# An attention and look-up-table block on eight cores: value weights in four more raw buffers, ordered first loads, 128-column score products

## The chip, the cores and the metric

The kernel runs as one program on the 8 cores of one Trainium2 chip. No core talks to another: each has its own share of the output rows. The metric is the device time of the slowest core, in microseconds (us). The engines of a core have their own instruction streams and meet only in semaphores: TensorE (PE) multiplies into the eight PSUM banks, VectorE (DVE), ScalarE (ACT) and GpSimd (POOL) work on elements, and SyncE (SP) only issues DMAs in this kernel before the change.

## What is computed

Four sequences of 512 tokens of width 1024 go through one transformer layer: layer norm, 32 causal heads of width 32, a projection, a residual, and then a second layer norm with a feed-forward weight that is stored as bit planes and a table of 16 values per output row.

```python
q = (x @ Wq.T + bq);  k = (x @ Wk.T + bk);  v = (x @ Wv.T + bv)      # 32 heads of 32
att = softmax(where(causal, q @ k.T / sqrt(32), -inf))
x = x + (att @ v) @ Wo.T + bo                                        # x here after its layer norm inside
w = take_along_axis(lut4, idx_of_4_bit_planes)                       # 1024 x 1024
x = x + layernorm(x) @ w.T + fbias     # rows with a norm over 64 take an 8-bit table instead
```

## The kernel before

Each core takes one sequence and two of its four tiles of 128 tokens as queries; it needs keys and values of all four tiles. The loads, conversions and products are written out by hand, engine by engine, and the order of the code is the order on each engine.

**Weights.** The weights come as chunks of 128 x 1024 floats, numbered by `n`: 0 and 1 are the first query and key group (Q0, K0), 2 to 9 the eight value chunks (V), from 10 the query and key chunks of the other seven groups (10 is Q1, 11 is K1), then output projection and feed-forward weight. A chunk is loaded raw (`load_w`, L399, on SP), rounded to the short float format fp32r by ACT (`split_hi`, L600, into `w_hi`), and the rest is computed as a second fp32r tile (`split_lo`, L368, L375, into `w_lo`) by POOL or DVE (`by_vector`, L130: DVE has chunks 2 to 11, POOL 0, 1 and 12). A product is then three fp32r products: high by high, high by low, low by high. There are two raw buffers (`RAW_RING`), so the load of chunk `n` waits for `split_lo(n - 2)`, and three of `w_hi` and `w_lo` (`RING`), so `split_hi(n)` waits until PE has used chunk `n - 3`.

**Start.** SP issues x tile 0, four constant rows, x1, chunk 0, x2, x3, chunk 1, small loads, chunk 2 and so on, without waiting until chunk 2 (L433 to L446). DVE takes statistics of each x tile (`x_statistics`), POOL makes 1/sqrt(variance) in six small steps (`rstd`, L502), DVE normalizes (`normalize`, L766), PE transposes (`turn_x`, L1159), ACT and DVE split the result into `xT_hi` and `xT_lo` (`x_hi`, `x_lows`). PE then runs Q0 (`project`), transposes tiles 2 and 3, runs K0, and the V stage (`value_step`, L1171): all eight PSUM banks are sums over the eight chunks.

**Between.** Behind the V stage ACT copies the eight banks to `values` (L671, in the order `EVACUATE`), and Q1 can start in the first bank that is free. `v_copied` counts the copies.

**Dequantizing.** All along DVE rebuilds the feed-forward weight: for each of eight output blocks `o` twelve steps (`dequantize`, L790): masks from bit planes and selects (`copy_predicated`, L802) between eight `leaf` tiles, that ACT (L635), POOL (L519) and for a few DVE (L807) compute. `leaves_of_chunk` says beside which chunk a leaf stands on ACT and POOL.

**Slots.** One head is one slot `s`, 32 of them. PE runs `scores(s + 1)`, transposes the negative row maxima of `s` (`fill` of kind "max", L1141, POOL makes them at L532 and L534), runs 12 steps of the next group's projection, every second slot `attend` (L1128), and `scores_turned(s)` (L1111): four products keys x queries of 128 x 256 with a row of minus the maximum in the stack, plus two masks. ACT takes the exponential (L709, L710). Of the keys' tiles 1 and 3 only the second query tile is used, so L710 takes half of their columns. Projections end with slot 22; the output and feed-forward products follow.

```python
            for n in range(2, 6):
                load_w(n)
            stack(0)                   # waits until K0 is split
                for place, tile in enumerate((0, 2, 1, 3)):
                    pe.matmul(st_ps[:, place * QN:(place + 1) * QN], ks[:, tile * P:(tile + 1) * P], qs,
                        mm = pe.transpose(tr_ps[0:ROWS, t * P:(t + 1) * P], max_cols[index % 2][:, t, :].bitcast(F32),
                                          ident[:, :])
```

## Time and profile before

| | |
|---|---|
| median of three runs | 329.18 us (327.51 to 329.98) |
| the profiled execution | 328.78 us |
| its slowest core, first to last instruction | 326.9 us; the others 322.0 to 326.5 |
| PE busy / DVE / ACT / POOL | 83% / 72% / 51% / 43% of the span |
| mean granted TensorE clock of that core | 0.949 |

The profile is one execution, on the slowest core. A busy PE is PE with a product in flight, and products overlap, so the distance from one start to the next says more than a duration. `x16` counts instructions; "[1.35 <-DVE ...]" behind a row is the time that the engine stood still before it, and what ended that.

### The profile page before, as it was taken

To read this page: it belongs to the slowest core of one execution; us is meant where nothing else is said; L and a number is where in the kernel's file an instruction comes from. 1 tells how busy PE (TensorE), PEld (TensorE's weight loads), DVE (VectorE), ACT (ScalarE), POOL (GpSimd) and SP (SyncE) were. 2 spreads that over 40 slices of the span, in tenths; PEclk is the share of its full clock that TensorE was granted. 3 is DMA by queue.
4 is the path that set the end of the run, shared out by engine and by line. 5 is a ranking of instruction groups with operands and counts; after the bars stand their busy time and mean duration, and the time that the engine had idled before them with its cause. 6 is when DMAs were issued, how large, how long until landed. Compare 5 with 4: busy or idle time off the path is not lost.

```text
span 326.9 us, 4466 instructions; the slowest of 8 cores (322.0 to 326.9 us)
## 1 busy us (share of the span) xinstructions
PE 270.6 (83%) x1593; PEld 210.1 (64%) x1593; DVE 233.9 (72%) x301; ACT 167.6 (51%) x249; POOL 140.0 (43%) x166
## 2 busy tenths in 40 slices
PE   0389999994978999998998799887787697759993
PEld 0379887873957777775876578664554375537872
DVE  1867979956997578976759578978968258777441
ACT  1225584364625686557656749388532735152610
...
GB/s 184 228 128 29 155 173 118 135 25 109 74 64 144 130 104 178 0 134 150 56 159 60 121 162 8 139 128 117 174 191 245 0 0 1 2 0 0 2 28 106
DMA packets 16386, 32.42 MB, mean 99 GB/s; under 512 B 7652, under 2 KB 7652, under 8 KB 16360
## 3 DMA queue, kind: packets, MB, share of 16 engines
...
q8 instruction: 15, 0.25, 0.4%
q14 instruction: 11, 0.09, 0.1%
...
## 4 chain that ended last, share of the span: by engine, by line
PE 30%; DVE 12%; POOL 10%; ACT 7%; issue 6%; SPq 2%; DMA 2%; DVEq 0%; POOLq 0%; ACTq 0%
PE score_ps L1215 5%; PE pv_ps L1128 5%; PE k_ps L1079 4%; POOL look L519 3%; POOL max_cols L532 3%; PE q_ps L1079 3%; PE st_ps L1111 3%; SPq L419 2%; POOL w_lo L375 2%; DVE look L802 2%; PE q_ps L1215 2%; ACT look L635 2%; DVE row_max L788 2%; DVE w_lo L375 2%; PE k_ps L1215 2%
## 5 line engine op out<-in xcount | busy, mean ns | idle before, releaser
L519 POOL TENSOR_SCALAR look<-low_bit,lut_diff,lut 128x1024 f32<-128x1024 f32 x30 | 49.0, 1637 | 59.1 <-DVE look L802 33.2
L532 POOL TENSOR_SCALAR max_cols<-row_max 128x2 fp32r<-128x2 f32 x32 | 28.1, 877 | 61.1 <-DVE row_max L788 61.1
L802 DVE COPY_PREDICATED look<-masks,look 128x1024 int32<-128x1024 uint16 x32 | 45.0, 1406 | 11.1 <-POOL look L519 9.5
L609 ACT ACTIVATE w_hi<-w_raw 128x1024 fp32r<-128x1024 f32 x29 | 30.6, 1060 | 22.0 <-DMA w_raw<-w_chunks 18.9
L802 DVE COPY_PREDICATED ffn_w<-masks,look 128x1024 int32<-128x1024 uint16 x24 | 38.1, 1587 | 0.6
L635 ACT ACTIVATE look<-low_bit,lut,lut_diff 128x1024 f32<-128x1024 f32 x22 | 27.2, 1238 | 5.3 <-DVE ffn_w L802 5.1
L815 DVE TENSOR_TENSOR masks<-words,places 128x1024 uint16<-128x1024 uint16 x32 | 29.2, 928 | 0.1
L787 DVE TENSOR_REDUCE row_max<-score_ps 128x1 f32<-128x256 f32 x32 | 13.4, 420 | 21.8 <-PE score_ps L1100 21.6
L1079 PE MATMUL k_ps<-xT_hi,w_hi 128*128 128x512 f32 (+1 forms) x72 | 28.8, 400 | 0.0
L709 ACT ACTIVATE probs<-st_ps 128x512 f32<-128x512 f32 x32 | 19.1, 598 | 18.6 <-PE st_ps L1114 17.8
L1079 PE MATMUL q_ps<-xT_hi,w_hi 128*128 128x256 f32 x64 | 22.4, 350 | 7.6 <-ACT values L671 4.5
L1128 PE MATMUL pv_ps<-probs,values 128*33 128x256 f32 (+1 forms) x256 | 27.6, 364 | 1.2 <-ACT probs L710 1.2
L375 POOL TENSOR_TENSOR w_lo<-w_raw,w_hi 128x1024 fp32r<-128x1024 f32 x10 | 24.8, 2476 | 8.7 <-ACT w_hi L609 8.7
L375 DVE TENSOR_TENSOR w_lo<-w_raw,w_hi 128x1024 fp32r<-128x1024 f32 x19 | 23.2, 1219 | 5.8 <-ACT w_hi L609 5.8
L1079 PE MATMUL k_ps<-xT_lo,w_hi 128*128 128x512 f32 (+1 forms) x72 | 26.6, 369 | 0.0
L1079 PE MATMUL k_ps<-xT_hi,w_lo 128*128 128x512 f32 (+1 forms) x72 | 26.6, 369 | 0.0
L1128 PEld LDWEIGHTS pv_ps<-probs,values 128*33 128x33 f32 x256 | 14.8, 122 | 13.5 <-issue 6.2
L1111 PE MATMUL st_ps<-stack 100*128 100x256 f32 x128 | 23.5, 307 | 0.0
L682 ACT ACTIVATE stack<-tr_ps 4x256 fp32r<-4x256 f32 x32 | 12.0, 377 | 22.1 <-PE tr_ps L1141 21.8
L788 DVE TENSOR_REDUCE row_max<-score_ps 128x1 f32<-128x512 f32 x32 | 21.8, 682 | 0.0
L1079 PEld LDWEIGHTS q_ps<-xT_hi,w_hi 128*128 128x128 f32 x64 | 14.3, 223 | 9.2 <-issue 7.4
L1079 PE MATMUL q_ps<-xT_lo,w_hi 128*128 128x256 f32 x64 | 20.0, 313 | 0.0
(196 smaller groups left out, 684.6 us busy)
## 6 DMA issues: line engine op xcount, KB each, us to landing
...
late<-w_chunks SPq DMA_DIRECT2D x3, 512.0 KB, 16.0
...
```

Of the source, the lines that this page charges most:

```text
L375: eng.tensor_tensor(lo, raw, hi, ALU.subtract).then_inc(w_lo_done[by_vector(n)], 1)
L519: pool.tensor_scalar(look_buffer(o, LEAF_TO[j]).bitcast(F32), low_bit[:, :], lut_diff[:, o, j:j + 1], lut[:, o, 2 * j:2 * j + 1], ALU.mult ...
L532: pool.tensor_scalar(hi, row_max[par][:, :], -1.0, None, ALU.mult).then_inc(neg_max_hi, 1)
L609: act.activation(w_hi[n % RING][:, :], raw_chunk(n), ACT.Copy).then_inc(w_hi_done, 1)
L635: act.activation(look_buffer(o, LEAF_TO[j]).bitcast(F32), low_bit[:, :], ACT.Identity, bias=lut[:, o, 2 * j:2 * j + 1], scale=lut_diff[:, ...
L788: dve.tensor_reduce(row_max[par][:, 1:2], score_ps[:, 512:1024], AXIS.X, ALU.max).then_inc(max_done, 1)
L802: dve.copy_predicated(dst, masks[plane][:, :], src).then_inc(dq_done, 1)
L815: dve.tensor_tensor(masks[plane][:, :].rearrange("p (s h) -> p s h", s=SPAN), halves.unsqueeze(1).to_broadcast([P, SPAN, D // SPAN]), plac ...
L1079: return pe.matmul(proj_bank(n % 2)[:, t0:t1], w[:, kt * P:(kt + 1) * P], xt[:, kt, t0:t1], start=start, stop=(i == STEPS - 1 and t1 == (Q ...
L1111: pe.matmul(st_ps[:, place * QN:(place + 1) * QN], ks[:, tile * P:(tile + 1) * P], qs, start=(place % 2 == 0), stop=False)
L1128: mm = pe.matmul(pv_ps[rows, q0:QN], values[:, tile, 2 * pair + place, :], probs[(2 * pair + place) % PROBS][:, at:at + QN - q0], start=(i ...
L1215: mm = pe.matmul(banks[OUT_BANKS[2 * t + half]], a[:, kt, tokens], w[:, half * 512:(half + 1) * 512], start=(kt == 0 and part == 0), stop= ...
```

## The change

- Value chunks get four raw buffers of their own, `early`, at the address of `attT_hi` and `attT_lo`, which are first written in slot 8. Chunks 2 to 5 load without a wait, and 10 and 11 go into the two old buffers as soon as chunks 0 and 1 are split.
- The first loads wait for each other on SP: chunk 0 for x0, x2 for x1, x3 for chunk 0, chunk 1 for x2.
- The constant rows of the stacks are written by two DMAs from POOL's queue; two ACT copies of 4 x 3072 elements between chunks go, and so does SP's load of those rows.
- POOL's `split_lo(0)` waits until tiles 0 and 1 are normalized, and `split_lo(1)` moves behind the last `rstd` and waits until all four are. DVE's statistics of tile 2 move behind the splits of tiles 0 and 1.
- Leaves of chunk 8 move to 9, those of chunk 10 to 11, and ACT's two of chunk 11 stand behind the first four of the eight copies to `values`.
- `scores_turned` computes only the 128 used columns for key tiles 1 and 3, side by side, so that one exponential of 768 columns replaces two.
- The maxima are turned by a plain fp32r product with an fp32r identity in place of an fp32 transpose.

```diff
+PRODUCTS = ((0, 0, 0), (2, 0, 2 * P), (1, P, 4 * P), (3, P, 5 * P))
+V_RAWS = 4
+def raw_home(n):
+    return RAW_RING + (n - V_CHUNK) % V_RAWS if V_CHUNK <= n < V_CHUNK + KT else n % RAW_RING
-    first = {3: (0, 0, 4), 5: (0, 4, 8), 7: (1, 0, 4), 8: (1, 4, 8), 10: (2, 0, 4)}
+    first = {3: (0, 0, 4), 5: (0, 4, 8), 7: (1, 0, 4), 9: (1, 4, 8), 11: (2, 0, 4)}
...
+            for i in range(2):
+                pool.dma_start(stack_of[i][ROW_MASK:ROWS, :, :],
+                               rows.unsqueeze(1).to_broadcast([ROWS - ROW_MASK, GH, QN + SEQ])).then_inc(rows_set, 16)
             for t in range(TILES):
-                if t >= OWN:
-                    split_lo(pool, t - OWN)
+                if t == OWN:
+                    pool.wait_ge(xn_done, OWN)
+                    split_lo(pool, 0)
                 pool.wait_ge(stats_done, t + 1)
                 rstd(ln_mv[:, t:t + 1, 1], [ln_rs[:, i, t:t + 1] for i in range(4)])
+            pool.wait_ge(xn_done, TILES)
+            split_lo(pool, 1)
...
-                    act.activation(probs[s % PROBS][:, 0:4 * P], st_ps[:, 0:512], ACT.Exp, scale=SCALE)
-                    act.activation(probs[s % PROBS][:, 4 * P:6 * P].rearrange("p (k q) -> p k q", q=P),
-                                   st_ps[:, 512:1024].rearrange("p (k q) -> p k q", q=QN)[:, :, P:QN],
-                                   ACT.Exp, scale=SCALE).then_inc(exp_done, 1)
+                    act.activation(probs[s % PROBS][:, :], st_ps[:, 0:6 * P], ACT.Exp, scale=SCALE)\
+                        .then_inc(exp_done, 1)
...
             x_normalize(0)
-            x_statistics(2)
             x_normalize(1)
             x_lows(0)
             x_lows(1)
+            x_statistics(2)
             x_statistics(3)
...
-                for place, tile in enumerate((0, 2, 1, 3)):
-                    pe.matmul(st_ps[:, place * QN:(place + 1) * QN], ks[:, tile * P:(tile + 1) * P], qs,
-                              start=(place % 2 == 0), stop=False)
+                for tile, q0, at in PRODUCTS:
+                    pe.matmul(st_ps[:, at:at + QN - q0], ks[:, tile * P:(tile + 1) * P], qs[:, q0:QN],
+                              start=(at % 512 == 0), stop=False)
...
-                        mm = pe.transpose(tr_ps[0:ROWS, t * P:(t + 1) * P], max_cols[index % 2][:, t, :].bitcast(F32),
-                                          ident[:, :])
+                        mm = pe.matmul(tr_ps[0:ROWS, t * P:(t + 1) * P], max_cols[index % 2][:, t, :],
+                                       identr[:, :], start=True, stop=True)
```

The first place is the start of SP's queue. Before, nothing waits up to the third chunk (`ffn_w<-x` is an x tile, `w_raw0` holds chunk 0):

```order
L433 DMA ffn_w<-x 128x1024
L435 DMA probs0<-rows 4x768
L437 DMA ffn_w<-x 128x1024
L403 DMA w_raw0<-w_chunks 128x1024
L437 DMA ffn_w<-x 128x1024 x2
L403 DMA w_raw1<-w_chunks 128x1024
L441 DMA bias<-bias_cols 128x24
L409 DMA words0<-qweight 128x4x32
```

Of the change:

```order
L449 DMA ffn_w<-x 128x1024 x2
L418 DMA w_raw0<-w_chunks 128x1024 [waits x_loaded0]
L449 DMA ffn_w<-x 128x1024 [waits x_loaded1]
L458 DMA bias<-bias_cols 128x24
L449 DMA ffn_w<-x 128x1024 [waits w_loaded0]
L418 DMA w_raw1<-w_chunks 128x1024 [waits x_loaded2]
L424 DMA words0<-qweight 128x4x32
```

At most two large loads are under way at a time now. The second place is POOL in the same stretch, of the change (before, each `w_lo` row stood ahead of the six `ln_rs` rows that it now follows, and waited for `w_hi_done` alone):

```order
L390 TENSOR_TENSOR w_lo0<-w_raw0,w_hi0 128x1024 [waits w_hi_done,xn_done]
L531 TENSOR_SCALAR ln_rs<-ln_mv 128x1 [waits stats_done]
L532 TENSOR_TENSOR ln_rs<-ln_rs,neg_half 128x1 [waits rstd_chain]
L536 TENSOR_TENSOR ln_rs<-ln_rs 128x1 [waits rstd_chain]
L390 TENSOR_TENSOR w_lo1<-w_raw1,w_hi1 128x1024 [waits w_hi_done,xn_done]
L583 CAST identb<-ident 128x128
```

K0 needs `w_lo1`, and it is now the last of POOL's works there. The third place is ACT around the end of the V stage, before (`ffn_w<-low_bit` and `look1<-low_bit` are the leaves, `w_hi2<-w_raw1` rounds chunk 11):

```order
L635 ACTIVATE ffn_w<-low_bit,lut,lut_diff 128x1024 [waits dq_done]
L635 ACTIVATE look1<-low_bit,lut,lut_diff 128x1024 [waits dq_done]
L609 ACTIVATE w_hi2<-w_raw1 128x1024 [waits w_loaded1,w_used]
L671 ACTIVATE values<-q_ps 128x16x32 [waits w_used]
L671 ACTIVATE values<-k_ps 128x16x32
L671 ACTIVATE values<-score_ps 128x16x32 x2
L671 ACTIVATE values<-st_ps 128x16x32 x2
```

and of the change:

```order
L640 ACTIVATE w_hi2<-w_raw1 128x1024 [waits w_loaded1,w_used]
L701 ACTIVATE values<-q_ps 128x16x32 [waits w_used]
L701 ACTIVATE values<-k_ps 128x16x32
L701 ACTIVATE values<-score_ps 128x16x32 x2
L666 ACTIVATE ffn_w<-low_bit,lut,lut_diff 128x1024 [waits dq_done]
L666 ACTIVATE look1<-low_bit,lut,lut_diff 128x1024 [waits dq_done]
L701 ACTIVATE values<-st_ps 128x16x32 x2
```

The two leaves have gone from ahead of the rounding of chunk 11 to the middle of the copies.

## Rows read from the trace of the kernel before

**Rows 1.** Windows by stage: length, busy us per engine (instructions), PEclk, DMA share, GB/s

```profile
0.00:18.70 18.70, 3.91 (x16) 3.14 (x16) 9.66 (x16) 5.50 (x7) 9.09 (x31) 1.00 0.78 208
31.00:77.00 46.00, 45.45 (x196) 35.89 (x194) 37.79 (x33) 24.44 (x19) 17.43 (x8) 1.00 0.43 120
77.00:86.00 9.00, 4.49 (x25) 4.25 (x24) 6.01 (x9) 8.15 (x12) 2.74 (x2) 0.81 0.42 74
100.00:216.00 116.00, 107.56 (x773) 84.08 (x773) 85.45 (x124) 73.36 (x126) 63.26 (x66) 0.99 0.44 115
216.00:263.00 47.00, 35.01 (x230) 22.84 (x229) 32.05 (x46) 26.88 (x47) 21.46 (x24) 0.85 0.48 128
293.00:300.00 7.00, 6.08 (x16) 4.63 (x17) 6.09 (x5) 0.00 (x0) 5.58 (x8) 0.52 0.00 0
```

**Rows 2.** Timeline of the start: start us, us, engine, instruction, idle before

```profile
4.02 1.29 DVE L760 BATCH_NORM_STATS2 ln_bn<-ffn_w 128x6 f32<-128x512 f32 x2 [4.02 <-DMA ffn_w<-x]
...
8.39 1.29 DVE L760 BATCH_NORM_STATS2 ln_bn<-ffn_w 128x6 f32<-128x512 f32 x2 [2.85 <-DMA ffn_w<-x]
...
12.38 2.34 POOL L375 TENSOR_TENSOR w_lo<-w_raw,w_hi 128x1024 fp32r<-128x1024 f32 x1
...
13.32 1.94 DVE L766 TENSOR_SCALAR ffn_w<-ffn_w,ln_mv,ln_rs 128x1024 f32<-128x1024 f32 x1
...
18.70 0.58 PE L1079 MATMUL q_ps<-xT_hi,w_hi 128*128 128x256 f32 x1 [1.41 <-DVE xT_lo L772]
...
18.95 2.38 POOL L375 TENSOR_TENSOR w_lo<-w_raw,w_hi 128x1024 fp32r<-128x1024 f32 x1 [1.86 <-ACT w_hi L609]
...
21.41 0.54 POOL L509 TENSOR_SCALAR ln_rs<-ln_mv 128x1 f32<-128x1 f32 x1
...
23.51 0.19 POOL L514 TENSOR_TENSOR ln_rs<-ln_rs 128x1 f32<-128x1 f32 x1
...
23.74 0.81 DVE L766 TENSOR_SCALAR ffn_w<-ffn_w,ln_mv,ln_rs 128x1024 f32<-128x1024 f32 x1 [1.86 <-POOL ln_rs L514]
...
25.49 0.36 PE L1079 MATMUL k_ps<-xT_hi,w_hi 128*128 128x256 f32 x1
```

**Rows 3.** Timeline between the V stage and the first slot

```profile
77.84 1.24 ACT L635 ACTIVATE ffn_w<-low_bit,lut,lut_diff 128x1024 f32<-128x1024 f32 x1 [6.79 <-DVE low_bit L824]
...
81.06 0.57 ACT L671 ACTIVATE values<-q_ps 128x512 f32<-128x512 f32 x1
...
81.78 0.55 PE L1079 MATMUL q_ps<-xT_hi,w_hi 128*128 128x256 f32 x1 [4.51 <-ACT values L671]
...
83.75 1.32 DVE L802 COPY_PREDICATED ffn_w<-masks,look 128x1024 int32<-128x1024 uint16 x1
...
93.57 0.41 DVE L787 TENSOR_REDUCE row_max<-score_ps 128x1 f32<-128x256 f32 x1
...
93.80 0.36 PE L1079 MATMUL q_ps<-xT_hi,w_hi 128*128 128x256 f32 x1 [1.35 <-DVE qk_parts L777]
```

**Rows 4.** Timeline of PE inside slots

```profile
143.46 0.72 PE L1111 MATMUL st_ps<-stack 100*128 100x256 f32 x4
144.02 0.23 PE L1113 MATMUL st_ps<-mask_kq,identb 128*128 128x128 bf16 x1
...
146.88 0.42 PE L1141 MATMUL tr_ps<-ident,max_cols 128*100 128x128 f32 x2 [0.20 <-ACT ffn_w L642]
147.06 0.48 PE L1079 MATMUL k_ps<-xT_hi,w_hi 128*128 128x512 f32 x1
...
148.65 1.50 PE L1128 MATMUL pv_ps<-probs,values 128*33 128x256 f32 x16
150.07 0.73 PE L1111 MATMUL st_ps<-stack 100*128 100x256 f32 x4
```

**Rows 5.** Groups by line and shape: busy us, mean ns | idle us before, releasers

```profile
L709 ACT ACTIVATE probs<-st_ps 128x512 f32<-128x512 f32 x32 | 19.1, 598 | 18.6 <-PE st_ps L1114 17.8
L710 ACT ACTIVATE probs<-st_ps 128x256 f32<-128x256 f32 x32 | 12.1, 379 | 0.0
```

More of the change, by code:

```diff
@@ L53, with raw_uses @@
 RAW_LAST = F_CHUNK - 3
+def raw_home(n):
+    return RAW_RING + (n - V_CHUNK) % V_RAWS if V_CHUNK <= n < V_CHUNK + KT else n % RAW_RING
+def raw_uses(n):
+    return sum(raw_home(i) == raw_home(n) for i in range(n))
 STEPS = 3 * KT
@@ L192, in build @@
         identb = sb("identb", [P, P], BF16)
+        identr = sb("identr", [P, P], F32R)
         mask_qk = sb("mask_qk", [P, P], BF16)
@@ L212, in build @@
         att = [sb(f"att{i}", [P, OWN, P]) for i in range(2)]
+        att_base = (nc.sbuf_base + 31) // 32 * 32
         attT_hi = sb("attT_hi", [P, GROUPS, QN], F32R)
+        early = nc.alloc_sbuf_tensor_at("early", [P, V_RAWS, D], F32, offset=att_base)
         attT_lo = sb("attT_lo", [P, GROUPS, QN], F32R)
+        raws = [w[:, :] for w in w_raw] + [early[:, i] for i in range(V_RAWS)]
         ffn_w = sb("ffn_w", [P, OTILES, KT, P])
@@ L282, in build @@
         words_loaded = [sem(f"words_loaded{i}") for i in range(2)]
-        w_loaded = [sem(f"w_loaded{i}") for i in range(RAW_RING)]
+        w_loaded = [sem(f"w_loaded{i}") for i in range(RAW_RING + V_RAWS)]
         w_last_loaded = [sem(f"w_last_loaded{i}") for i in range(F_CHUNK - RAW_LAST)]
@@ L399, in load_w @@
             def load_w(n):
-                if n >= RAW_RING:
-                    wait_low(sp, n - RAW_RING)
-                sp.dma_start(w_raw[n % RAW_RING][:, :], w_chunks[n]).then_inc(w_loaded[n % RAW_RING], 16)
+                if raw_uses(n):
+                    wait_low(sp, max(i for i in range(n) if raw_home(i) == raw_home(n)))
+                sp.dma_start(raw_chunk(n), w_chunks[n]).then_inc(w_loaded[raw_home(n)], 16)
             def load_words(o):
@@ L431, in load_late, with load_x @@
                     sp.dma_start(raw_chunk(n), w_chunks[n]).then_inc(w_last_loaded[n - RAW_LAST], 16)
-            sp.dma_start(x_in[0], x[0:P, :]).then_inc(x_loaded[0], 16)
-            sp.dma_start(probs[0][0:ROWS - ROW_MASK, :], rows).then_inc(rows_loaded, 16)
-            for t in range(1, TILES):
+            def load_x(t):
                 sp.dma_start(x_in[t], x[t * P:(t + 1) * P, :]).then_inc(x_loaded[t], 16)
-                if t == 1:
-                    load_w(0)
+            load_x(0)
+            load_x(1)
+            sp.wait_ge(x_loaded[0], 16)
+            load_w(0)
+            sp.wait_ge(x_loaded[1], 16)
+            load_x(2)
+            sp.dma_start(bias[:, :, :], bias_cols).then_inc(small_loaded, 16)
+            sp.wait_ge(w_loaded[0], 16)
+            load_x(3)
+            sp.wait_ge(x_loaded[2], 16)
             load_w(1)
-            sp.dma_start(bias[:, :, :], bias_cols).then_inc(small_loaded, 16)
             load_words(0)
@@ L444, in _ @@
             load_words(1)
-            for n in range(2, 6):
+            for n in range(V_CHUNK, V_CHUNK + V_RAWS):
                 load_w(n)
+            for n in range(V_CHUNK + KT, V_CHUNK + KT + RAW_RING):
+                load_w(n)
+            load_w(V_CHUNK + V_RAWS)
             stack(0)
-            load_w(6)
             load_words(2)
-            for n in range(7, QK_CHUNK + 2):
+            for n in range(V_CHUNK + V_RAWS + 1, V_CHUNK + 2 * V_RAWS):
                 load_w(n)
             load_words(3)
-            for n in range(QK_CHUNK + 2, QK_CHUNK + 5):
-                load_w(n)
+            load_w(QK_CHUNK + 4)
             load_words(4)
@@ L655, in _ @@
             for n in range(3, QK_CHUNK + 4):
-                if n in (6, 9):
-                    act.wait_ge(rows_loaded, 16)
-                    act.activation(stack_of[n % 2][ROW_MASK:ROWS, :, :],
-                                   probs[0][0:ROWS - ROW_MASK, :].unsqueeze(1)
-                                   .to_broadcast([ROWS - ROW_MASK, GH, QN + SEQ]), ACT.Copy).then_inc(rows_set, 1)
                 split_hi(n)
                 for o, j in leaves_of_chunk(n):
-                    if leaf_engine(o, j) == BY_SCALAR:
+                    if leaf_engine(o, j) == BY_SCALAR and n < QK_CHUNK + 3:
                         leaf(o, j)
@@ L668, in _ @@
             for b in EVACUATE:
+                if b == EVACUATE[TILES]:
+                    for o, j in leaves_of_chunk(QK_CHUNK + 3):
+                        if leaf_engine(o, j) == BY_SCALAR:
+                            leaf(o, j)
                 tile, half = divmod(b, 2)
@@ L1124, in attend @@
                     pe.wait_ge(pv_copied, pair)
-                for i, (tile, q0, at) in enumerate(((0, 0, 0), (2, 0, 2 * P), (1, P, 4 * P), (3, P, 5 * P))):
+                for i, (tile, q0, at) in enumerate(PRODUCTS):
                     for place in range(2):
```

12 lines of the change are left out of this document (6 added, 6 removed).

## The prediction

> **What bounds the kernel now.** I read the windows by stage first: PE's busy time against the stretch says where a gain on another engine can count. In the V stage PE works 45.45 of 46.00 us, in the slots with projections 107.56 of 116.00 [rows 1]. There only PE's own work, or its idle half microsecond, is worth anything. Three stretches are different: up to 18.70 us PE has 3.91 us of work, from 77 to 86 it has 4.49 of 9, and from 216 on 35.01 of 47 [rows 1]. For the first two the timelines show what ends last.
>
> At the start it is a chain from the x tiles. DVE has statistics of tile 0 at 4.02 and then stands 2.85 us for tile 1, whose statistics start at 8.39. Normalizing tile 1 starts at 13.32 and takes 1.94 beside POOL's `split_lo` (12.38 to 14.72), against 0.81 for a tile without it. Q0 starts at 18.70, 3.4 behind the end of that step. K0 at 25.49 waits for tiles 2 and 3: POOL runs `split_lo(1)` from 18.95, only then the last `rstd` (21.41 to 23.70, so 2.3), and DVE normalizes at 23.74 [rows 2].
>
> Behind the V stage PE stands 4.51 us until Q1 at 81.78, so V ends at 77.27. The copy that frees Q1's bank starts only at 81.06. ACT was in a leaf: it had waited 6.79 us for DVE's `low_bit`, and got it at 77.84 [rows 3]. Then DVE is the late one: from a select at 83.75 to the first maximum of slot 0 at 93.57, 9.8 us, and Q2 still waits 1.35 for DVE's parts of Q1 [rows 3].
>
> **The change, part by part.** The sum is made against the profiled execution, 328.78 us, which is 0.4 under the median shown, 329.18.
>
> *Start.* Chunk 0, x2, x3 and chunk 1 no longer share the DMA engines with x1. Tile 0 came at 4.02 and tile 1 at 8.39 with all of them under way, so tile 1 now comes between these; I take 6.4, near the middle. The statistics need 1.29 and about 0.3 of small work (estimate): 8.0. `rstd` 2.3: 10.3. Normalizing without `split_lo` beside it 0.81: 11.1. Q0 3.4 behind: 14.5 in place of 18.70. But K0 gets less. Statistics of tile 2 now stand behind those splits, 14.5 to 16.0, and of tile 3 to 17.5; the two `rstd` end at 18.3 and 20.6, tile 3 is normalized at 21.4, and `split_lo(1)`, now last, takes its 2.4 to 23.8. K0 at 23.85 in place of 25.49: **-1.6**. If tile 1 comes as late as before (2.0 later) it is 25.85, +0.4; with tile 1 as early as it can be (a second load right behind 4.02, about 5.6) it is -2.4.
>
> The row DMAs on POOL I cost at nothing: POOL's first `rstd` needs statistics that end at about 5.5, and their data is wanted only at the first scores, near 78. If the issue holds POOL beyond 5.5, each microsecond delays Q0 by nearly one, since `rstd(0)` then ends at 7.8 against 8.0 for tile 1's statistics.
>
> *V stage.* Chunks 2 to 5 load without a wait and two ACT copies of rows go. PE can gain only its idle 0.55 there [rows 1]: **-0.5**. The moved leaves stay hidden behind products, as ACT is busy 24.44 of 46 us there [rows 1]; if they did not stay hidden, one costs 1.24 [rows 3].
>
> *Between.* Counting from V's end T: Q1 was at T+4.5, the first maximum at T+16.3. The first four copies no longer stand behind leaves. The first starts at about T+0.25, Q1 at T+0.8, and four copies of 0.57 end at T+2.5. The leaf that DVE's select waits for then takes 1.24, to T+3.75, and 9.8 of DVE work put the first maximum at T+13.55: **-2.75**. PE's own 3.7 is not all kept, because DVE is then the late one: PE was free 10.7 behind Q1's start (93.80 - 1.35 - 81.78), so now at T+11.5 or, at full clock, up to a microsecond sooner, and Q2 waits 2 to 3 us in place of 1.35. If DVE's order lets the parts of Q1 pass ahead of selects, the whole 3.7 is kept; if the leaf needs all eight copies (four more, 2.3), only 0.5 is.
>
> *The clock.* Where PE stood 4.51 us, the granted clock of the stretch fell to 0.81, and at 293 to 300 it is 0.52, that is nearly all of it at the lower level of 1.2 GHz, not 2.4 [rows 1]. The wait before Q2 may bring such a fall where there was none. At 0.81 products take 1/0.81 = 1.235 times as long; over a stretch of 12 us, half of it filled with products, that is 12 x 0.5 x 0.235 = +1.4. The bounds are nothing and that; I take **+0.5**, as the wait is nearer to the 1.35 of before than to 4.51.
>
> *Slots.* Of four score products, which start 0.14 apart (0.56 for four, [rows 4]), two have half the columns. Bounds: nothing, if the stationary side sets the 0.14; -0.07 each, if the columns do. I take half, -0.07 for a slot. In the 23 slots with projections PE is busy 93% of the time, so -0.07 x 23 x 0.93 = -1.5; in the last nine the scores stand in the chain of exponentials, -0.6. The maxima's two transposes take 0.18 [rows 4]; as fp32r products of as many columns I take no change (bounds -0.09, half, to +0.29, below). One exponential: the step from 256 to 512 columns costs 598 - 379 = 219 ns [rows 5], so 768 columns take 817 in place of two starts of 598 and 379. These overlap in part, so bounds are 0 and -0.16. ACT is hidden behind PE while there are projections; it counts only in the last nine slots, where I take -0.05 x 9 = -0.5. Together **-2.6**.
>
> For the score products the Trainium skill ("TensorE: Matmul & The Clock Gate", section Back-to-back issue gap) gives 56 ns for 128 and 109 for 256 columns at full clock. The row has 0.14 for 256, so the row and the page differ, and the row decides. By the page's step of 53 ns for each product the slot term would be about -3.7 and the time 321.1.
>
> *Sum.* -1.6 - 0.5 - 2.75 + 0.5 - 2.6 = -6.95: 321.8 for an execution like the profiled one, and with the 0.4 to the median **322.2 us**.
>
> **Rivals.**
>
> *Short fp32r products are slow (slower than before).* No fp32r product before has under 256 columns: all are 256 or 512 [rows 2, 3, 4], and the change brings in four of 128 for each slot, two scores and two maxima. What a 128-column product costs here is seen only for fp32: `attend` has four of 256 and four of 128 columns in 1.42 us [rows 4], twelve units of 0.118, with only 33 of the array's columns each and two heads in different columns of it. One that fills the array costs from 0.118 to twice that, 0.237. If fp32r below 256 falls to that pace, a slot gets 2 x (0.237 - 0.14) + 2 x (0.237 - 0.09) = +0.49, and 32 slots at about 0.95 are +15. In place of the -2.1 of the scores that gives 322.2 + 2.1 + 15 = 339; with 0.118 it is no loss. The point from which it decides is where slots give back the other terms: -4.85 over 30 slots, +0.16 a slot. For it: the 256-wide form computes halves that nobody uses, and the fp32 form of the transposes shows that the fp32r data was there to use. Against it: fp32r at 512 columns keeps one pace with that at 256 (0.23 and 0.14), and nothing in the trace shows a step.
>
> *The gains are given back.* Tile 1 comes as late as before, and `split_lo(1)` at the end eats what is left: start 0. The hole before Q2 takes +1.4 of clock. Slots give a quarter, -0.7. With -0.5 and -2.75: about -2.5, so 326.6; with only -0.5 between, 328.9. For it: K0 now stands 2.4 behind the last normalization, where it was 0.9, and the DMA engines carried 208 GB/s before at a share of 0.78 [rows 1], so what the first loads gain, the later lose. Against it: 4.51 us of standing PE is plain, and its cause is moved.
>
> A part of that rival could come from the POOL queue: if its row DMAs are slow to issue while DVE works, `rstd(0)` is late by up to one DVE step of 1.29 [rows 2], +1.3. The Trainium skill ("SBUF — State Buffer", section SBUF: two separate sides) tells of such a thing, a DMA issued from GpSimd that waits while DVE holds their shared port; before has no large DMA on POOL, so no row bears on it.
>
> *More is gained.* DVE's chain gets shorter by all of PE's 3.7, x1 lands at 5.6, and the scores give 0.14 a slot: 328.78 - 2.4 - 0.5 - 3.7 - 4.7 + 0.4 = 317.9 or lower.
>
> **How the numbers follow.** The forecast has 0.57 (its own range 318.5 to 325.5), the gains given back 0.20 (325.5 to 330), slow short products 0.18 (331 to 341), more gain 0.05 (below 318.5). A range from 317.5 to 330 takes in the first two and some of the last, and leaves out about 0.2. A measurement of this kernel can tell about 1% from no change: 325.9 and 332.5. Faster by more: 0.57, the 0.05 and a part of the 0.20, together 0.65. Slower by more: nearly all of the slow products, 0.17. Between: 0.18.
>
> **What the profile would show.** Start: tile 1's statistics near 6.4, Q0 near 14.5, K0 near 23.9 with `w_lo` of chunk 1 as its releaser. V stage without idle. Q1 within 1 us of V's end, copies ahead of the leaf, the first maximum near T+13.5, and a wait of 2 to 3 us before Q2 with a lower granted clock beside it. Slots: the four score products of the first of [rows 4] in 0.42 to 0.56 before the mask, the two maxima within 0.18, the exponential near 0.82. The forecast is wrong if K0 is not earlier than 25, if the four score products with the maxima take over 0.9 in place of 0.74, or if the first maximum stays at T+16.

## The result, and the profile after

The changed kernel takes 326.33 us (median of 17 runs, 323.95 to 329.85), the kernel before beside it 329.61. The ratio is 0.9922, 95% interval 0.9899 to 0.9946: faster by 2.6 us by the ratio, 3.3 by the medians, where 6.95 were forecast. The ratio leaves out executions in which one die ran longer at a lower clock. The profile of the changed kernel is that of core 4, span 323.2 us; the mean of the eight spans is 321.2 us, and 324.3 before.

Windows by stage of the changed kernel (columns as in [rows 1]):

```profile
0.00:18.70 18.70, 4.36 (x18) 3.59 (x19) 7.56 (x13) 4.73 (x6) 8.67 (x27) 1.00 0.80 182
31.00:77.00 46.00, 45.99 (x208) 37.16 (x208) 37.26 (x33) 19.72 (x18) 18.33 (x8) 1.00 0.27 76
77.00:86.00 9.00, 8.22 (x50) 6.84 (x49) 8.80 (x10) 7.30 (x12) 4.78 (x3) 1.00 0.37 114
86.00:100.00 14.00, 9.45 (x51) 8.33 (x50) 13.84 (x15) 3.37 (x5) 5.95 (x4) 0.76 0.24 69
100.00:216.00 116.00, 107.31 (x781) 84.72 (x780) 85.83 (x126) 73.87 (x108) 63.06 (x66) 0.99 0.44 115
216.00:263.00 47.00, 37.52 (x236) 27.21 (x237) 32.42 (x49) 26.40 (x38) 21.38 (x24) 0.82 0.47 127
```

V has no idle time left (45.99 of 46.00), and the hole behind it is nearly closed: 8.22 us of PE in 77 to 86. A new one stands at 86 to 100, with the granted clock at 0.76. The start is not better.

Timeline of its start:

```profile
2.21 1.38 POOL L572 DMA_DIRECT2D stack<-rows  x2
5.98 1.29 DVE L788 BATCH_NORM_STATS2 ln_bn<-ffn_w 128x6 f32<-128x512 f32 x2 [5.98 <-DMA ffn_w<-x]
...
9.93 1.29 DVE L788 BATCH_NORM_STATS2 ln_bn<-ffn_w 128x6 f32<-128x512 f32 x2 [2.42 <-DMA ffn_w<-x]
...
14.00 0.81 DVE L794 TENSOR_SCALAR ffn_w<-ffn_w,ln_mv,ln_rs 128x1024 f32<-128x1024 f32 x1 [1.86 <-POOL ln_rs L536]
...
18.25 0.58 PE L1107 MATMUL q_ps<-xT_hi,w_hi 128*128 128x256 f32 x1 [1.41 <-DVE xT_lo L800]
...
25.24 2.36 POOL L390 TENSOR_TENSOR w_lo<-w_raw,w_hi 128x1024 fp32r<-128x1024 f32 x1 [0.93 <-DVE ffn_w L794]
...
27.66 0.39 PE L1107 MATMUL k_ps<-xT_hi,w_hi 128*128 128x256 f32 x1 [1.35 <-POOL w_lo L390]
```

Against [rows 2] both tiles come later, 5.98 and 9.93 (in the mean of the cores 5.19 in place of 4.53 and 8.87 in place of 8.02). Normalizing tile 1 does take 0.81 and Q0 follows 4.25 behind its start, but K0 now waits for `w_lo`. Between V and the slots:

```profile
77.76 0.69 DVE L852 TENSOR_SCALAR low_bit<-masks 128x1024 f32<-128x1024 uint16 x1
...
78.56 4.77 POOL L541 TENSOR_SCALAR look<-low_bit,lut_diff,lut 128x1024 f32<-128x1024 f32 x2 [6.77 <-DVE low_bit L852]
78.70 0.60 ACT L701 ACTIVATE values<-q_ps 128x512 f32<-128x512 f32 x1 [4.53 <-PE tr_ps L1204]
79.44 0.36 PE L1107 MATMUL q_ps<-xT_hi,w_hi 128*128 128x256 f32 x1 [0.78 <-ACT values L701]
...
80.11 2.13 DVE L843 TENSOR_TENSOR masks<-words,places 128x1024 uint16<-128x1024 uint16 x2
...
80.62 1.26 ACT L666 ACTIVATE ffn_w<-low_bit,lut,lut_diff 128x1024 f32<-128x1024 f32 x1
...
82.37 2.15 DVE L830 COPY_PREDICATED ffn_w<-masks,look 128x1024 int32<-128x1024 uint16 x1
...
92.98 0.41 DVE L815 TENSOR_REDUCE row_max<-score_ps 128x1 f32<-128x256 f32 x1
93.21 0.55 PE L1107 MATMUL q_ps<-xT_hi,w_hi 128*128 128x256 f32 x1 [4.55 <-DVE qk_parts L805]
```

The copies stand ahead of the leaves and Q1 waits 0.78 in place of 4.51 [rows 3]. But DVE's way to the first maximum is the longer one, and PE stands 4.55 us in front of Q2. The hole has moved. The kernel before had these rows in the same place:

```profile
77.90 2.74 POOL L519 TENSOR_SCALAR look<-low_bit,lut_diff,lut 128x1024 f32<-128x1024 f32 x2 [9.17 <-DVE low_bit L824]
...
81.19 1.23 DVE L375 TENSOR_TENSOR w_lo<-w_raw,w_hi 128x1024 fp32r<-128x1024 f32 x1 [2.79 <-ACT w_hi L609]
82.33 1.29 DVE L815 TENSOR_TENSOR masks<-words,places 128x1024 uint16<-128x1024 uint16 x2
```

There DVE waited 2.79 us for ACT's rounding of chunk 11, which stood behind the two leaves. That wait is gone on every core. In its place DVE now works beside POOL's two leaves, and both take longer: the two mask steps 2.13 in place of 1.29, the select 2.15 in place of 1.32, POOL's leaves 4.77 in place of 2.74. Some 1.1 to 1.2 of the 2.79 us are left.

Inside a slot, and the group of the exponential (columns as in [rows 5]):

```profile
143.00 0.66 PE L1139 MATMUL st_ps<-stack 100*128 100x256 f32 x4
143.50 0.23 PE L1141 MATMUL st_ps<-mask_kq,identb 128*128 128x128 bf16 x1
...
146.38 0.39 PE L1169 MATMUL tr_ps<-identr,max_cols 128*100 128x128 f32 x2 [0.20 <-ACT ffn_w L673]
146.61 0.45 PE L1107 MATMUL k_ps<-xT_hi,w_hi 128*128 128x512 f32 x1
```

```profile
L739 ACT ACTIVATE probs<-st_ps 128x768 f32<-128x768 f32 x32 | 26.0, 812 | 18.8 <-PE st_ps L1142 18.4
```

Four score products hold PE 0.50 us in place of 0.56, the two maxima 0.23 in place of 0.18 [rows 4]; the one exponential takes 812 ns.

Since one core is not eight, I took from the traces of all cores the starts of five events and their means: the first K0 product, V's end (end of its last product), the first maximum, the exponentials of slots 0 and 22, and the end.

| us, mean of 8 cores | K0 | K0 to V's end | to first maximum | to exponential 0 | to exponential 22 | to the end | end |
|---|---|---|---|---|---|---|---|
| before | 25.29 | 51.78 | 16.30 | 5.41 | 115.43 | 110.03 | 324.25 |
| changed | 26.60 | 51.01 | 14.28 | 6.38 | 113.54 | 109.37 | 321.19 |
| difference | +1.31 | -0.77 | -2.02 | +0.97 | -1.89 | -0.66 | -3.06 |
| forecast | -1.6 | -0.5 | -2.75 | +0.5 | -1.5 | -1.1 | -6.95 |

2.9 of the 3.9 us that are missing are missing at the start. Up to the first exponential the gains and losses nearly cancel (-0.5, where -4.35 were forecast); what the change keeps is made in the slots.

### The profile page after: what moved, and what is told of

It is laid out like the page before. It is cut to its first block, busy times and chain, and to the rows that moved or that the text cites. A ratio compares the mean times of both kernels' runs of the same rounds, so it can differ in the third digit from the quotient of the medians.

```text
span 323.2 us, 4436 instructions; the slowest of 8 cores (318.9 to 323.2 us)
## 1 busy us (share of the span) xinstructions
PE 269.2 (83%) x1593; PEld 212.3 (66%) x1593; DVE 232.7 (72%) x301; ACT 159.9 (49%) x215; POOL 143.3 (44%) x169
## 4 chain that ended last, share of the span: by engine, by line
PE 40%; DVE 26%; POOL 13%; issue 9%; ACT 8%; DMA 3%; DVEq 0%; SPq 0%; POOLq 0%
PE k_ps L1107 8%; DVE look L830 6%; PE pv_ps L1156 5%; POOL look L541 5%; PE score_ps L1243 5%; DVE ffn_w L830 4%; PE q_ps L1107 4%; DVE masks L843 4%; PE st_ps L1139 3%; DMA ffn_w<-x 3%; DVE w_lo L390 3%; PE q_ps L1243 2%; PE tr_ps L1184 2%; POOL w_lo L390 2%; PE k_ps L1243 2%
## 5 line engine op out<-in xcount | busy, mean ns | idle before, releaser
L541 POOL TENSOR_SCALAR look<-low_bit,lut_diff,lut 128x1024 f32<-128x1024 f32 x30 | 52.0, 1736 | 53.0 <-DVE look L830 31.5
L830 DVE COPY_PREDICATED ffn_w<-masks,look 128x1024 int32<-128x1024 uint16 x24 | 39.0, 1623 | 0.6
L739 ACT ACTIVATE probs<-st_ps 128x768 f32<-128x768 f32 x32 | 26.0, 812 | 18.8 <-PE st_ps L1142 18.4
L640 ACT ACTIVATE w_hi<-w_raw 128x1024 fp32r<-128x1024 f32 x21 | 22.2, 1057 | 19.4 <-DMA w_raw<-w_chunks 12.9
L1139 PE MATMUL st_ps<-stack 100*128 100x128 f32 (+1 forms) x128 | 22.4, 300 | 0.0
L1107 PE MATMUL q_ps<-xT_hi,w_lo 128*128 128x256 f32 x64 | 20.0, 312 | 0.0
```

The source lines that it names most:

```text
L541: pool.tensor_scalar(look_buffer(o, LEAF_TO[j]).bitcast(F32), low_bit[:, :], lut_diff[:, o, j:j + 1], lut[:, o, 2 * j:2 * j + 1], ALU.mult ...
L640: act.activation(w_hi[n % RING][:, :], raw_chunk(n), ACT.Copy).then_inc(w_hi_done, 1)
L739: act.activation(probs[s % PROBS][:, :], st_ps[:, 0:6 * P], ACT.Exp, scale=SCALE)\
L830: dve.copy_predicated(dst, masks[plane][:, :], src).then_inc(dq_done, 1)
L1107: return pe.matmul(proj_bank(n % 2)[:, t0:t1], w[:, kt * P:(kt + 1) * P], xt[:, kt, t0:t1], start=start, stop=(i == STEPS - 1 and t1 == (Q ...
L1139: pe.matmul(st_ps[:, at:at + QN - q0], ks[:, tile * P:(tile + 1) * P], qs[:, q0:QN], start=(at % 512 == 0), stop=False)
```

## Experiments

Ratios are to the kernel before, run beside each on the same chip; 95% intervals in brackets.

**The start.** Four kernels, each undoing a part. `a1_loads`, the first loads without their waits:

```diff
             load_x(0)
             load_x(1)
-            sp.wait_ge(x_loaded[0], 16)
             load_w(0)
-            sp.wait_ge(x_loaded[1], 16)
             load_x(2)
...
```

> The changed kernel with its first loads in the order and without the waits of before (x0, x1, chunk 0, x2, x3, chunk 1); all else as changed. Mean over the cores in the changed kernel: statistics of tile 1 at 8.9 us, Q0 at 17.2, K0 at 26.6. Theory 'order': the K0 chain is set by the order of work on POOL and DVE, and the waits between the loads gain nothing for tile 1; then tile 1 at 8.0 to 9.0, K0 at 26.0 to 26.8, time within 0.5 us of the changed kernel. Rival 'loads': the waits do hold the other loads off tile 1, and without them it comes at 10 or later, K0 at 27.5 or later, time +1.

`a2_rows`, the row DMAs moved on POOL:

```diff
-            for i in range(2):
-                pool.dma_start(stack_of[i][ROW_MASK:ROWS, :, :], ...
             for t in range(TILES):
...
             split_lo(pool, 1)
+            for i in range(2):
+                pool.dma_start(stack_of[i][ROW_MASK:ROWS, :, :], ...
```

> The changed kernel with the two DMAs of the constant rows issued from POOL's queue only behind split_lo(1). Theory 'rows': these DMAs, issued at 2.2 and 3.0 us, take DMA engines from x0 and x1; without them tile 0 at 4.2 on all cores (now up to 6.1) and tile 1 at 6.5 to 7.5 (now 8.9), K0 at 24.5 to 25.5 (now 26.6), time -1 to -2 us. Rival: tile 1 stays within 0.4 of 8.9 and K0 within 0.4 of 26.6, because two loads of 512 KB on all eight cores at once take that long.

`a3_order`, the order on POOL and DVE:

```diff
             for t in range(TILES):
-                if t == OWN:
-                    pool.wait_ge(xn_done, OWN)
-                    split_lo(pool, 0)
+                if t >= OWN:
+                    split_lo(pool, t - OWN)
...
             x_normalize(0)
+            x_statistics(2)
             x_normalize(1)
```

> The changed kernel with POOL's and DVE's order of before in the start: split_lo(0) ahead of the third rstd and split_lo(1) ahead of the fourth without a wait for normalizing, tile 2's statistics between the two normalizations. Theory 'order': K0 no longer stands behind split_lo(1); K0 at 25.0 to 25.6 (now 26.6), Q0 up to 1 us later than 17.2, time -1 to -1.5 us. Rival 'loads': K0 stays at 26.3 or later, since tiles 2 and 3 or chunk 1 come late by the waits between the loads.

`a4_start`, all three (the rows behind `split_lo(1)`), and the same again with more rounds:

> The changed kernel with its whole start as before: loads without waits, the order of before on POOL and DVE, and the row DMAs on POOL only behind split_lo(1). K0 at 25.3 as before (changed kernel 26.6). If the start is what the change lost, the time is 1.0 to 1.6 us under the changed kernel's; if a later stretch absorbs it (the V stage waits for loads, for example), within 0.5.

> The changed kernel with the whole start of before and the row DMAs late, once more with five rounds: K0 at 24.8 (changed kernel 26.1 to 26.6). If the 1.8 us last to the end, its ratio to the kernel before is 0.986 to 0.990, where the changed kernel has 0.992 to 0.9945.

| mean of 8 cores | statistics of tile 1 | Q0 | K0 | ratio |
|---|---|---|---|---|
| before | 8.02 | 18.34 | 25.29 | |
| changed | 8.87 | 17.19 | 26.60 | 0.9922 |
| a1_loads | 7.56 | 15.88 | 25.23 | 0.9917 [0.9884, 0.995] |
| a2_rows | 7.27 | 15.86 | 25.14 | 0.9887 [0.9848, 0.9926] |
| a3_order | 8.67 | 19.32 | 26.28 | 0.9923 [0.9894, 0.9952] |
| a4_start | 7.59 | 17.93 | 24.79 | 0.9896 [0.9845, 0.9946] |
| a4_again | 7.72 | 18.18 | 25.18 | 0.9886 [0.984, 0.9932] |
| d0_after, changed again | 8.34 | 16.76 | 26.11 | 0.9945 [0.991, 0.9979] |
| d1_after, changed again | 8.54 | 16.86 | 26.28 | 0.992 [0.9871, 0.997] |
| e5_rows_act (below), rows not from POOL | 7.18 | 15.84 | 25.22 | 0.9884 [0.9836, 0.9931] |

The changed kernel, taken three times, has tile 1 at 8.34 to 8.87 and K0 at 26.11 to 26.60. "Rows" holds for both: without those DMAs in the way tile 1 comes 1.1 to 1.6 us earlier and K0 1.0 to 1.5, and `e5_rows_act`, which takes them off POOL's queue, has much the same. The theory missed for tile 0, which still comes at 4.27 to 6.31; why that one is late on some cores stays open. In the time none of the four kernels stands clear of the changed one. The surprise is `a1_loads`, where both theories missed: without the waits tile 1 comes earlier, not later. The transfers show what is different. First the changed kernel, then `a2_rows`, then `a1_loads`, core 0, from 6 to 8 us, by DMA queue (packets, MB, share of 16 engines; q0 is POOL's):

```profile
DMA packets 78, 0.20 MB, mean 98 GB/s; under 512 B 28, under 2 KB 28, under 8 KB 78
q1 hardware_dynamic: 46, 0.17, 80.3%
q0 software_dynamic: 32, 0.02, 14.6%
```

```profile
DMA packets 143, 0.50 MB, mean 252 GB/s; under 512 B 20, under 2 KB 20, under 8 KB 143
q1 hardware_dynamic: 143, 0.50, 61.6%
```

```profile
DMA packets 134, 0.50 MB, mean 248 GB/s; under 512 B 13, under 2 KB 13, under 8 KB 134
q1 hardware_dynamic: 134, 0.50, 89.0%
```

With the waits, POOL's small packets come in between the last ones of tile 1, and the rate is 98 GB/s; with the same waits and the rows later it is 252. Without the waits the rows pass at 8 to 14 us (on core 0 q0 has no packet before 8), behind tile 1. On core 0 itself tile 1 is then no earlier (8.35 against 8.18), with more loads under way; the gain is in the mean of the eight. Why the rows' packets come later there is not shown; that SP's queue is then never empty would fit. `a3_order` has K0 at 26.28, inside what the changed kernel itself shows, where 1.0 to 1.6 less were expected: there tile 1 is still late.

**Between.** `c1_leaves` puts the leaves back:

```diff
-    first = {3: (0, 0, 4), 5: (0, 4, 8), 7: (1, 0, 4), 9: (1, 4, 8), 11: (2, 0, 4)}
+    first = {3: (0, 0, 4), 5: (0, 4, 8), 7: (1, 0, 4), 8: (1, 4, 8), 10: (2, 0, 4)}
```

> The changed kernel with the leaves at their chunks of before (8 and 10) on ACT and POOL, all ahead of the eight copies to values. Theory 'leaf': PE stands 4.5 us again behind V and the first maximum comes 16.3 behind V's end (changed 14.3), time +2. Rival 'load': chunk 11 and the four raw buffers make the copies early anyway, PE stands 1 us or less and the time is within 0.5.

`h1_raws` gives all chunks two raw buffers and the load order of before:

```diff
 def raw_home(n):
-    return RAW_RING + (n - V_CHUNK) % V_RAWS if V_CHUNK <= n < V_CHUNK + KT else n % RAW_RING
+    return n % RAW_RING
```

> The changed kernel with two raw buffers for all chunks and the load order of before behind chunk 1, as before; the rest as changed. Theory 'raws': the early chunks give DVE 1.5 us between K0 and the last low_bit ahead of the slots (51.6 us before, 50.1 in the changed kernel), and chunk 11 is rounded early only by them; without them low_bit is 51.5 or more behind K0, DVE waits 2 us or more for chunk 11's high part, first maximum 67 us behind K0 (changed kernel 65.3), time +1.5. Rival: the leaves alone give it, first maximum within 0.5 of 65.3 behind K0 and time within 0.5.

`e5_rows_act` has ACT copy the rows again:

```diff
             for n in range(3, QK_CHUNK + 4):
+                if n in (6, 9):
+                    act.wait_ge(rows_loaded, 16)
+                    act.activation(stack_of[n % 2][ROW_MASK:ROWS, :, :], ...
                 split_hi(n)
```

> The changed kernel with the constant rows loaded on SP's queue (behind the biases) and copied into the stacks by ACT ahead of chunks 6 and 9, as before, in place of the two DMAs from POOL's queue. Theory 'copies': these two copies of 4 x 3072 elements stood ahead of DVE's work on ACT in the V stage; the last low_bit ahead of the slots is 51.6 us behind K0 again (changed kernel 50.07 on every core at full clock), PE has half a microsecond of standing in V again, and the first maximum comes 66.8 behind K0 (65.3). Rival: 50.1 and 65.3, and it was something else, such as the order of loads. The start gains as in the run with the row DMAs late: K0 at 25.1.

They gave 0.9953 [0.9928, 0.9978], 0.9935 [0.9906, 0.9964] and 0.9884 [0.9836, 0.9931]. The stretch from K0 to the first maximum has two halves, at DVE's last `low_bit` ahead of it. Cores that ran at full clock from K0 to the end of V (their number in brackets):

| us | K0 to low_bit | low_bit to maximum |
|---|---|---|
| before (8) | 51.62 | 16.45 |
| changed (8) | 50.07 | 15.22 |
| c1_leaves (3) | 50.03 | 16.43 |
| h1_raws (2) | 50.02 | 15.21 |
| e5_rows_act (7) | 50.09 | 15.23 |

The second half is the leaves': undone, its 1.2 us come back, DVE waits 2.78 for the rounding of chunk 11 again, and PE stands 3.7 us:

```profile
79.49 1.23 DVE L390 TENSOR_TENSOR w_lo<-w_raw,w_hi 128x1024 fp32r<-128x1024 f32 x1 [2.78 <-ACT w_hi L640]
80.08 0.55 PE L1107 MATMUL q_ps<-xT_hi,w_hi 128*128 128x256 f32 x1 [3.73 <-ACT values L701]
```

(timeline of `c1_leaves`, core 3). In the time the 2 us that "leaf" expected do not show: 0.9953, and 0.9945 for the changed kernel beside it (`d0_after`). The first half comes back with none of the three, so "raws" and "copies" both fell as single causes. The timeline of ACT and DVE in the kernel before suggests what joined there:

```profile
64.98 1.24 ACT L635 ACTIVATE look<-low_bit,lut,lut_diff 128x1024 f32<-128x1024 f32 x1 [2.50 <-DVE ffn_w L802]
66.25 2.77 ACT L659 ACTIVATE stack<-probs 4x3072 fp32r<-4x3072 f32 x1
69.05 2.00 ACT L609 ACTIVATE w_hi<-w_raw 128x1024 fp32r<-128x1024 f32 x2
...
70.14 1.23 DVE L375 TENSOR_TENSOR w_lo<-w_raw,w_hi 128x1024 fp32r<-128x1024 f32 x1 [2.70 <-ACT w_hi L609]
```

A late leaf of chunk 8 and a row copy stood one behind the other ahead of chunk 9, and DVE waited 2.70. `c1_leaves` has the leaf and no copy, `e5_rows_act` the copy and the leaf elsewhere, and neither loses anything in this half. So taking either away would be enough, which would be why undoing one shows nothing. That is a reading and not shown: a kernel with both back was not run. That the raw buffers give nothing by themselves, `h1_raws` shows, on its two cores at full clock.

**What holds the first slots.** PE stands 4.5 us before Q2. `b2_max` has the first maximum two selects earlier, `g1_spread` fewer steps ahead of the slots and more in each:

```diff
-            look_up(DQ_BEFORE - 1)
+            look_up(DQ_BEFORE - 3)
             qk_lo_part(1, Q)
             maximum(0)
```

> The changed kernel with DVE's qk_lo(1, Q) and the maximum of slot 0 two selects (with their leaves) earlier. Theory 'DVE order': what is left of the hole between V and slot 1 is DVE's order, 14.3 us from the end of V to the first maximum and 4.55 us of standing PE before Q2; now 8 to 9 us and under 1 us of standing, no lower clock at 90 to 97, and the first exponential 3 to 5 us earlier; time -3 to -4.5. Rival 'postponed': the two selects and leaves (6.3 us of DVE) stand in front of the maximum of slot 1 instead, and the time is within -1.5 to 0.

```diff
-DQ_BEFORE = DQ_FIRST * DQ_OPS - 2
+DQ_BEFORE = DQ_FIRST * DQ_OPS - 6
-DQ_FOUR_SLOTS = 7
+DQ_FOUR_SLOTS = 8
```

> The changed kernel with four dequantizing steps fewer ahead of the first maximum (30 in place of 34) and two of them a slot in place of 7 in four slots, so that they end at slot 33 in place of 35. Moving the maximum alone put the two steps in front of the next one. Theory 'backlog': what holds the first slots is how much of DVE's dequantizing stands ahead of them, and spread over the slots it is hidden behind PE; first maximum 6 to 9 us behind V's end (now 14), the first interval between exponentials at most 6 us (4.3 now, 11.1 with the maximum alone moved), time -3 to -5. Rival 'DVE bound': the slots with projections get longer by what they take over, at 2 steps of 1.3 us and their leaves a slot, and the time is within 1 us.

`i1_leaves_act` takes DVE's own leaves to ACT, beside the changed kernel once more:

```diff
-    return BY_VECTOR if o == DQ_FIRST - 1 and j >= 4 else (BY_SCALAR, BY_POOL)[j % 2]
+    return BY_SCALAR if o == DQ_FIRST - 1 and j >= 4 else (BY_SCALAR, BY_POOL)[j % 2]
...
             qk_hi_part(1, Q)
+            leaf(DQ_FIRST - 1, 4)
+            leaf(DQ_FIRST - 1, 5)
             split_hi(QK_CHUNK + 5)
+            leaf(DQ_FIRST - 1, 6)
             qk_hi_part(1, K)
+            leaf(DQ_FIRST - 1, 7)
...
-            look_up(DQ_BEFORE - 1)
+            look_up(DQ_BEFORE - 2)
```

> The changed kernel with the last four leaves of the third block computed by ACT in place of DVE (four times 0.8 us or more on DVE, 1.26 on ACT), and the first maximum two selects earlier. Theory 'amount': DVE is freed of 3.2 to 5 us that are put nowhere else on it; first maximum 8 to 11 us behind V's end, and, unlike with the maximum alone moved, the first interval between exponentials is 6 to 9 us (4.3 now, 11.1 there), so that the second exponential comes 2 to 4 us earlier than in the changed kernel, time -2 to -3.5. Rival: the selects wait for ACT's leaves, the second exponential within 0.7 us and the time too.

> The changed kernel as it is, beside the two others: ratio 0.992 to 0.9945, first maximum 14.3 us behind V's end, PE standing 4.5 us before Q2.

| mean of 8 cores | V's end to first maximum | exponential 0 | exponential 1 | exponential 22 | ratio |
|---|---|---|---|---|---|
| d1_after | 14.30 | 98.32 | 102.56 | 211.94 | 0.992 [0.9871, 0.997] |
| b2_max | 8.27 | 92.87 | 104.03 | 212.79 | 0.9982 [0.9962, 1.0002] |
| g1_spread | 8.26 | 92.90 | 97.91 | 217.70 | 1.0079 [1.005, 1.0108] |
| i1_leaves_act | 10.92 | 94.08 | 102.93 | 212.42 | 0.992 [0.9874, 0.9966] |

All three close most of the hole (PE stands 0.20 us before Q2 in `b2_max`, core 4, and 1.47 in `i1_leaves_act`, core 6; in `g1_spread` no such wait is left) and none is faster. `b2_max` pays in the next slot, where PE waits for the second maximum (core 4; the interval that follows is 11.2 us):

```profile
98.01 0.55 PE L1125 MATMUL score_ps<-stack 98*128 98x256 f32 x1 [4.13 <-DVE row_max L816]
```

`g1_spread` wins 4.7 us up to the second exponential and loses 10.4 from there to the twenty-third; in its stretch 100 to 216 (core 4) DVE is busier, 88.54 us, and PE less, 102.36 against 107.31 above:

```profile
100.00:216.00 116.00, 102.36 (x728) 80.17 (x727) 88.54 (x126) 67.46 (x97) 59.17 (x60) 0.96 0.39 103
```

So the slots can't take DVE's steps over without loss: DVE is 74% busy there in the changed kernel, and with more of them PE waits 2.2 us for DVE's maxima in this stretch, where it had no such wait, 2.8 for POOL's in place of 1.3, and 5.6 for ACT's rows of the stack in place of 3.4 (core 4). With the leaves on ACT, "amount" fell as well: DVE's rows lengthen instead (core 6), a select of 1.3 us takes 3.52 beside POOL's `split_lo`, and another waits for ACT's leaf:

```profile
86.43 3.52 DVE L834 COPY_PREDICATED ffn_w<-masks,look 128x1024 int32<-128x1024 uint16 x1
...
93.88 1.33 DVE L834 COPY_PREDICATED look<-masks,look 128x1024 int32<-128x1024 uint16 x1 [1.37 <-ACT look L666]
```

```profile
86.35 2.42 POOL L390 TENSOR_TENSOR w_lo<-w_raw,w_hi 128x1024 fp32r<-128x1024 f32 x1 [2.68 <-ACT w_hi L640]
```

What in the end sets the second exponential at 102.5 to 104 in the other three stays open: a lower clock (6.8 us at half on six of `i1_leaves_act`'s cores, from 95 to 105) covers part of it.

**The slots.** `b3_wide` has 256-wide score products and two exponentials again, `b4_fp32max` the fp32 transposes:

```diff
-                for tile, q0, at in PRODUCTS:
-                    pe.matmul(st_ps[:, at:at + QN - q0], ks[:, tile * P:(tile + 1) * P], qs[:, q0:QN],
+                for place, tile in enumerate((0, 2, 1, 3)):
+                    pe.matmul(st_ps[:, place * QN:(place + 1) * QN], ks[:, tile * P:(tile + 1) * P], qs,
...
```

> The changed kernel with score products 256 columns wide for all four key tiles and two exponentials, as before. Four products take 563 ns before and 498 in the changed kernel. Theory 'PE': the 65 ns a slot count in the slots with projections and the one exponential in the last nine, +1.5 to +2.5 us. Rival: hidden, within 0.5.

```diff
-                        mm = pe.matmul(tr_ps[0:ROWS, t * P:(t + 1) * P], max_cols[index % 2][:, t, :],
-                                       identr[:, :], start=True, stop=True)
+                        mm = pe.transpose(tr_ps[0:ROWS, t * P:(t + 1) * P], max_cols[index % 2][:, t, :].bitcast(F32),
+                                          ident[:, :])
```

> The changed kernel with the maxima turned by an fp32 transpose as before. The pair of fp32r products holds PE 230 ns in the changed kernel, the pair of transposes 181 in the one before. If PE bounds the slots, time -0.05 x (23 x 0.93 + 9) = -1.5 us, and the pair at 181; if POOL's negative maxima or DVE set the slots' pace, within 0.4.

`b3_wide` has 0.999 [0.9954, 1.0026]: with wide products nearly all of the gain is gone, some 0.6% or 2 us (`h1_raws` on the same chip has 0.9935; the changed kernel itself was not run there). In the traces it is 1.4 to 1.6 us from the first exponential to the end. Short products and one exponential together are thus the largest gain that lasts; how much each gives was not taken apart. `b4_fp32max` has 0.9924 [0.989, 0.9959], and the changed kernel beside it (`d0_after`) 0.9945 [0.991, 0.9979]; the pair takes 0.18 again (core 0), but the times can't be told apart:

```profile
141.92 0.43 PE L1169 MATMUL tr_ps<-ident,max_cols 128*100 128x128 f32 x2 [0.20 <-ACT ffn_w L673]
142.10 0.48 PE L1107 MATMUL k_ps<-xT_hi,w_hi 128*128 128x512 f32 x1
```

> The changed kernel as it is, once more beside the runs below. In the four runs of the start the V stage ran for 10 to 18 us at a granted clock of 0.81 on nearly all cores, and took 52.0 to 52.5 us from K0 to its end where the changed kernel took 51.0. If an earlier K0 brings that on, it is absent here (51.0, K0 at 26.6). If it belongs to the chip on which those ran, it appears here too when this is the same chip, at 52 or more.

From K0 to its end V took 52.0 to 52.5 us in the first four kernels of the start: of the 1.5 us that `a2_rows` has gained at K0, 1.1 are left at the first exponential. In `d0_after` it took 51.0 us on four cores and 52.4 on the four where the records show a granted clock near 0.81, with K0 where it was in the changed kernel: the earlier K0 of the other runs did not bring that on. Window 38 to 53, core 0 and core 4:

```profile
38.00:53.00 15.00, 15.00 (x58) 12.45 (x58) 12.50 (x10) 6.93 (x7) 7.37 (x4) 0.82 0.63 175
```

```profile
38.00:53.00 15.00, 15.00 (x66) 12.06 (x65) 12.46 (x10) 5.82 (x6) 6.27 (x4) 1.00 0.68 162
```

**Together.** `f1_start_max` is `a4_start` with `b4_fp32max`; `f2_all` has `g1_spread` too, `i2_best` in its place `i1_leaves_act`.

> The same with fp32 transposes of the maxima as well. The pair takes 181 ns in place of 230; alone it gave 0.5 us between the first and the twenty-third exponential and no difference in time outside its interval. Expected 0.0 to 0.8 us below the run beside it.

> The changed kernel with the start of before (row DMAs behind split_lo(1)), fp32 transposes of the maxima and the spread dequantizing. If the parts add: K0 at 24.8 (-1.8), the maxima -0.05 us a slot, the spread as in the run of it alone; 321 to 323 us, below every other kernel. If the spread gives nothing: 324 to 326.

> The start of before with the row DMAs late, fp32 transposes of the maxima, and the four leaves on ACT with the maximum earlier. If the parts add: 0.9875 less 0.6 to 1.0 per cent, ratio 0.977 to 0.982. If the leaves give nothing: 0.986 to 0.989.

`f1_start_max` 0.9875 [0.9839, 0.991], `f2_all` 1.0005 [0.9986, 1.0024], `i2_best` 0.985 [0.9796, 0.9904]. `i2_best` (median 324.12) is the fastest that was run; beside it the changed kernel has 0.992, and their intervals overlap a little. It misses the 0.977 to 0.982 that the parts would add up to, and is not to be told from `f1_start_max`.

## Why the forecast was wrong in size

The sign of the whole was right, and the place between V and the slots; the size was not, and the start went the other way. By its steps:

- **Start, -1.6: wrong, +1.3.** Two steps failed. "The row DMAs on POOL I cost at nothing" looked at POOL's time alone: POOL was indeed free at 3.6 and its first `rstd` at 7.60 followed the statistics at once. It is the DMA engines that they took, and `a2_rows` gives that back: 1.0 to 1.5 us at K0. And "tile 1 comes between 4.02 and 8.39": it came at 8.87 in the mean, above the upper end. Its bound took for granted that fewer loads at once can't be slower. Even without the DMAs the term is not there: in `a2_rows` tile 1 comes at 7.27, not 6.4, and K0 at 25.14, 0.15 ahead of the kernel before. K0 at 26.60 is also past the 25 that the forecast itself named as its sign of being wrong. The rest of the chain held: Q0 4.25 behind the second normalization's start (0.81 and 3.4), `split_lo(1)` the last to release K0, and 17.7 from tile 1 to K0 where the sum had 17.45.
- **V stage, -0.5:** -0.77; its idle time is gone, as said.
- **Between, -2.75:** -2.02. The copies come first, as said, and DVE is the late one. But the link from the leaf to DVE's select was misread: the select shows no wait for it, before or after. What held DVE was the rounding of chunk 11 behind the leaves, 2.79. That the select then started 3.71 behind V's end, where the sum had 3.75, is luck: DVE's own steps beside POOL set it. Its work from select to maximum was taken as 9.8 and took 10.6 (82.37 to 92.98), as the select takes 0.83 longer beside POOL, and PE stood 4.55, not 2 to 3.
- **Clock, +0.5:** the stretch that stands for it, from the first maximum to the first exponential, is 0.97 longer, inside the bounds of 0 and 1.4. The granted clock is 1.00 in 77 to 86, where it was 0.81, and 0.76 in 86 to 100: the fall moved with the hole.
- **Slots, -2.6:** -2.55 in all, though its two parts are -1.89 and -0.66 where -1.5 and -1.1 were forecast. -0.07 a slot for the scores was measured at -0.065 (563 to 498 ns, median of 32 slots on each core). The maxima, taken at nothing, cost +0.05 (181 to 230 ns), within the bounds. On PE that would eat most of the gain, but `b4_fp32max`, which takes it back, gains only 0.3 to 0.6 us from the first to the twenty-third exponential; why so little counts is not shown. The exponential, 817 forecast, takes 812.

Of the rivals, "gains given back" came nearest (326.6), with its first reason, the start, but a worse one than it named. That its number fits is luck: it had the slots at -0.7, and they gave -2.55. "Short fp32r products are slow" fell: the third score product holds PE 61 ns before the fourth starts, and a 256-column one 118. The 0.14 of the forecast was a mean of unequal steps (202, 118, 119 and 123 ns before). What the forecast had left out is that the fourth product still takes 117 up to the mask, so one of two short products gains. The step of 57 agrees with the 53 ns of the Trainium skill ("TensorE: Matmul & The Clock Gate", section Back-to-back issue gap), whose formula is for a product by itself. For a stream of weight loads and products the same section of the Trainium skill has about 81 ns at 128 columns; the 61 measured here are under that, and the measurement decides.

The rule of the Trainium skill ("SBUF — State Buffer", section SBUF: two separate sides) on a DMA from GpSimd that DVE holds up is not shown by any run here. POOL issued its two DMAs at 2.21 in 1.38 us, ahead of DVE's first work; in `a2_rows`, beside DVE's work, the two took 1.80 (core 0).
